# GpSimd's first maximum over partitions placed among its constants, and the order of two weights' scales on VectorE

**Profile.** How to read it: one execution, slowest core, us unless ns; L and a number is a source line. 1 busy time by engine, 2 the same in 40 slices (tenths; PEclk the granted TensorE clock), 3 DMA queues, 4 the chain that set the end, 5 groups by cost and what they waited for, 6 DMA issues and landing times.

```text
span 622.9 us, 10902 instructions
## 1 busy us (share of the span) xinstructions
PE 519.5 (83%) x3766; PEld 409.1 (66%) x3766; DVE 432.0 (69%) x989; ACT 335.2 (54%) x798; POOL 222.3 (36%) x232
## 2 busy tenths in 40 slices
PE   3979971458637999999989989999898988898996
PEld 2757750124225999999988888676565766575785
DVE  4988998999997366666663248566665565554776
ACT  1588715345547677777752473355555464555630
POOL 2110003032224522222214123765665656566610
PEclk9997967667776999999999999998999898998999
DMA  8980000029000000000000101166665566675676
GB/s 270 381 316 0 1 0 0 1 69 282 2 1 1 27 27 27 27 28 26 2 3 1 51 22 28 47 176 180 185 176 170 163 189 189 175 194 164 202 303 222
DMA packets 43898, 67.38 MB, mean 108 GB/s; under 512 B 11022, under 2 KB 27015, under 8 KB 43716
## 3 DMA queue, kind: packets, MB, share of 16 engines
q1 hardware_dynamic: 36868, 64.62, 33.4%
q0 software_dynamic: 6976, 2.07, 1.6%
HBM read 66.81 MB, written 17.20 MB: 135 GB/s over the span
## 4 chain that ended last, share of the span: by engine, by line
PE 37%; DVE 22%; issue 18%; POOL 12%; ACT 5%; DMA 5%; SPq 1%; POOLq 0%; DVEq 0%; ACTq 0%; another core or an unknown queue 0%
POOL region L694 6%; POOL y_rows L703 5%; PE ps L964 5%; PE ps L743 5%; PE ps L745 5%; PE ps L744 4%; PE ps L750 4%; DMA region<-y_rows 3%; PE ps L921 3%; PE ps L954 2%; PE ps L936 2%; DVE region L1748 2%; PE ps L1117 2%; DVE region L1759 1%; DVE region L1734 1%
## 5 line engine op out<-in xcount | busy, mean ns | idle before, releaser
L1117 PE MATMUL ps<-region 128*128 128x352 f32 x256 | 92.8, 487 | 6.4 <-ACT region L1453 4.0
L703 POOL DMA_INDIRECT y_rows<-region x60 | 62.5, 1041 | 51.8 <-ACT region L1445 36.9
L694 POOL DMA_INDIRECT region<-x_rows,region x64 | 68.0, 1062 | 20.2 <-issue 18.0
L743 PE MATMUL ps<-nTh,high 128*128 128x272 f32 (+2 forms) x248 | 73.7, 297 | 0.4 <-ACT region L1381 0.4
L744 PE MATMUL ps<-nTl,high 128*128 128x272 f32 (+2 forms) x248 | 71.1, 287 | 0.0
L1804 DVE TENSOR_TENSOR region<-ps,region 32x136 f32<-32x136 f32 x128 | 38.1, 297 | 39.0 <-PE ps L921 37.5
L1468 ACT ACTIVATE high<-region 88x512 fp32r<-88x512 f32 x64 | 40.4, 631 | 41.3 <-PE ps L745 22.4
L1117 PEld LDWEIGHTS ps<-region 128*128 128x128 f32 x256 | 45.6, 199 | 24.1 <-ACT region L1453 5.6
L653 POOL COPY region<-region 32x544 f32<-32x544 f32 x32 | 26.4, 825 | 94.9 <-DVE region L1823 93.4
L1952 DVE SCALAR_TENSOR_TENSOR region<-region,ps 128x176 f32<-128x176 f32 x64 | 25.4, 396 | 49.6 <-ACT region L1458 22.5
L745 PE MATMUL ps<-nTh,pairs_low 128*128 128x272 f32 x192 | 55.0, 287 | 0.0
(11 more groups left out here) (265 smaller groups left out, 1364.0 us busy)
## 6 DMA issues: line engine op xcount, KB each, us to landing
region<-moe_w SPq DMA_DIRECT2D x64, 352.0 KB
region<-moe_w SPq DMA_DIRECT2D x64, 176.0 KB
y_rows<-zrow SPq DMA_DIRECT2D x1, 6528.0 KB, 26.3
region<-y_rows SPq DMA_DIRECT2D x8, 768.0 KB, 10.2
region<-wqkv SPq DMA_DIRECT2D x8, 384.0 KB, 3.1
region<-ffn_w SPq DMA_DIRECT2D x2, 1024.0 KB, 8.1
region<-patches SPq DMA_DIRECT2D x3, 384.0 KB, 8.3
region<-patches SPq DMA_DIRECT2D x1, 1152.0 KB, 10.7
```

Of the source, the lines that this page charges most:

```text
L694: nc.gpsimd.indirect_dma_start(out=xb[m8], out_offset=None, in_=x_rows, in_offset=bass.IndirectOffsetOnAxis(ap=sloti[:, at:at + 1], axis=0 ...
L703: nc.gpsimd.indirect_dma_start(out=y_rows, out_offset=bass.IndirectOffsetOnAxis(ap=sld[m8], axis=0), in_=yb[m], in_offset=None, bounds_che ...
L743: nc.tensor.matmul(out, parts_a[0], parts_b[0], start=first, stop=False)
L1117: mm = nc.tensor.matmul(ps[:, 2 + m % 2, 0:2 * EI], xbT[m % 2][:, c, :], w13[m][:, c, :], start=(c == 0), stop=(c == DC - 1))
```

**Starting point.**

| what | value |
|---|---|
| median of 3 runs | 623.94 us (622.04 to 626.12) |
| the profiled execution, its own time | 624.79 us |
| span of its trace | 622.9 us |
| mean granted clock of TensorE | 0.914 |
| busy: PE, DVE, ACT, POOL | 519.5, 432.0, 335.2, 222.3 us |
| chain that ended last: PE, DVE, issue, POOL | 37%, 22%, 18%, 12% |
| DMA engines from 4 to 45 us | busy 9 tenths |

**Computes.**

```python
def fake_quant_nvfp4(x, global_scale):
    xb = x.reshape(sh[:-1] + (sh[-1] // BLOCK, BLOCK))
    amax = jnp.max(jnp.abs(xb), axis=-1, keepdims=True)
    sc = jnp.clip(amax / FP4_MAX * global_scale, 0.0, FP8_MAX)
    sc8 = sc.astype(jnp.float8_e4m3fn).astype(jnp.float32)
    dq = sc8 / global_scale
    a = jnp.clip(jnp.abs(xb) / safe_dq, 0.0, FP4_MAX)
    q = jnp.sign(xb) * _FP4_VALS[jnp.digitize(a, _FP4_MIDS)]
    return (q * dq).reshape(sh)

def nvfp4_linear(x, w, s_in):
    s_w = FP8_MAX * FP4_MAX / jnp.max(jnp.abs(w))      # one maximum over the whole weight
    xq, wq = fake_quant_nvfp4(x, s_in), fake_quant_nvfp4(w, s_w)
    return jnp.einsum('bsh,oh->bso', xq, wq)
```

**Patch.** On GpSimd, `largest(0)` is moved from behind the constants to a place ahead of the identity's affine select; `largest(1)` stays where it was, behind the mask and the IOTA. On VectorE, the first weight's scales are put ahead of the second weight's maxima, and the divisions are taken out of `weight_scales` and written at its calls.

```diff
@@ GpSimd
             nc.gpsimd.memset(cls_row[0:1, 1:2], 1.0).then_inc(s_const, 1)
+            def largest(m):
+
+                pool.wait_ge(s_wmx, m + 1)
+                nc.gpsimd.partition_all_reduce(wmx_all[:, m:m + 1], wmx[:, m:m + 1], P, RMAX).then_inc(s_wmxa, 1)
+
+            largest(0)
             nc.gpsimd.affine_select(out=ident[:, :], in_=ident[:, :], compare_op=ALU.not_equal, fill=1.0, base=0,
                                     pattern=[[-1, P]], channel_multiplier=1).then_inc(s_ident, 1)
...
-            def largest(m):
-
-                pool.wait_ge(s_wmx, m + 1)
-                nc.gpsimd.partition_all_reduce(wmx_all[:, m:m + 1], wmx[:, m:m + 1], P, RMAX).then_inc(s_wmxa, 1)
-
-            largest(0)
             largest(1)
@@ VectorE, weight_scales
-                link(block_scales(wam[:, m, :], [wsc[:, i, :] for i in range(3)], wscm, wscb[0] if m == 2 else wscb[m][:, 0:NBW], m, m == 2))
-                weight_divide(wraw[m], wsc[:, 2, :], m).then_inc(s_wdiv, 1)
+                return block_scales(wam[:, m, :], [wsc[:, i, :] for i in range(3)], wscm, wscb[0] if m == 2 else wscb[m][:, 0:NBW], m, m == 2)
@@ VectorE
             weight_maxima(0)
+            scaled = mark(weight_scales(0))
             weight_maxima(1)
-            weight_scales(0)
-            weight_scales(1)
+            after(scaled)
+            weight_divide(wraw[0], wsc[:, 2, :], 0).then_inc(s_wdiv, 1)
+            link(weight_scales(1))
+            weight_divide(wraw[1], wsc[:, 2, :], 1).then_inc(s_wdiv, 1)
             round_weight(0)
@@ VectorE, later
                 if o == 0:
-                    weight_scales(2)
+                    link(weight_scales(2))
+                    weight_divide(wraw[2], wsc[:, 2, :], 2).then_inc(s_wdiv, 1)
```

**Estimate beforehand.** Bound by TensorE until 40 us, then by waits through ScalarE and VectorE. Gain about zero; added switches cost 11 or 4 us after slack, leaning long with a little off: 9.3 us, giving 633.2 us, range 627 to 637 us.

**Outcome.** The edit cost 1.4% of the run time.

| | before | after |
|---|---|---|
| median of 10 runs each, interleaved | 624.23 us (622.04 to 626.12) | 632.74 us (629.59 to 634.67) |
| span of the trace | 622.9 us | 631.4 us |
| mean granted clock of TensorE | 0.914 | 0.916 |
| busy: PE, DVE, ACT, POOL | 519.5, 432.0, 335.2, 222.3 us | 515.0, 430.7, 335.3, 223.5 us |

The ratio is 1.0135, 95% interval 1.0109 to 1.016: 8.5 us slower. No engine has much more work to do (GpSimd 1.2 us more, the most of all), and the mean granted clock is the same within 0.002; the time is a wait.

The account below looks back on a forecast made before the run.

Parts of the forecast that it names:

- The main cause: GpSimd, IOTA between the first two maxima: if IOTA needs other code, two more code switches; slower by over 1% given 0.75.
- The gain: GpSimd's first maximum ends near 11.4 us, 2.4 us earlier, ahead of a point where VectorE isn't awaited: about zero.
- the shortening of VectorE's work: VectorE, from the earlier first maximum: some 1.4 us less, off the path since ScalarE's norm follows its own squares.
- the second load: GpSimd, code switch between IOTA and the second maximum: taken as 9.3 us, like the one ahead of IOTA.
- the long figure: 9.3 us for each added GpSimd switch, because the DMA engines are as busy there as in the 9.26 us case.
- The two priced cases: Second maximum ends at 32.6 us, or 25.6 us with switches of 5.8 us; VectorE 11 or 4 us later.
- The allowance that was taken off: A little taken off the long case's 11 us delay, leaving 9.3 us.
- The slack: The mixing at 49.70 us had waited 0.45 us for ScalarE; only that much of VectorE's delay is absorbed.

**Why the prediction was right, and which term was off.**

- **The main cause was named.** The kernel became 8.5 us slower (632.74 against 624.23 us, ratio 1.0135) because GpSimd's IOTA now stands between its first two maxima over partitions. With that one IOTA moved ahead of the first maximum, and all else of the change kept, the kernel took 624.26 us beside 624.81 us for the one before. With the IOTA put between the maxima of the old kernel, VectorE untouched, it took 631.45 us. The Trainium skill, page GPSIMD Engine Reference, section 2.1 Instruction dispatch, says that the first call to a freshly loaded kernel pays a load of about 6 us "with no visible profile instruction". The 5.8 to 6.6 us ahead of later maxima (nine cases in six traces) agree with it; the 8.69 and 9.13 us ahead of IOTA under DMA traffic are more.
- **How the trace of before told it.** A maximum whose input was there at 10.83 us and that started at 13.47 us, behind 9.26 us of "issue"; another behind 5.80 us of "issue"; and none of this where one maximum followed another. That affine select and memset run under the maximum's code was in the same trace, since they followed it at once. That IOTA doesn't was inferred, and held.
- **The gain was put at about zero, and was.** The forecast had the first maximum end near 11.4 us; it ended at 11.48 us. It put the shortening of VectorE's work at 1.4 us; with the IOTA ahead of both maxima VectorE's second scales started 0.6 us earlier, of which 0.2 us came from an earlier arrival of the weight. That term was too large, but it lies off the path, as was forecast: the mixing waits for ScalarE, and ScalarE for TensorE's last tile. The 0.25 us by which the mixing came earlier are those by which TensorE had begun earlier (9.72 against 9.96 us).
- **The step that was off is a term of the sum: the second load.** The forecast took 9.3 us, from the 9.26 us ahead of the first maximum in the trace of before, for both loads and had the second maximum end at 32.6 us, VectorE 11.4 us behind and the kernel 11 us later, then took a little off, to 9.3 us. The first added load measured 9.13 us, the second 6.19 us; the maximum ended at 29.20 us and VectorE was 8.00 us behind. The forecast's reason for the long figure, that the DMA engines are busy, did not hold for the second: at 373 GB/s the load ahead of IOTA was long, and at 381 GB/s right behind it the one ahead of the maximum was as short as in a quiet stretch (6.19 and 5.97 us against 5.95 and 6.46 us). The two priced cases, 11 and 4 us, lay on both sides of the 8.5 us. The allowance that was taken off, without a row behind it, brought the total to 9.3 us, near the measurement; that closeness is luck.
- **The slack was right.** Of 8.00 us, 0.45 us was to be absorbed ahead of the mixing, which leaves 7.55 us; it started 7.47 us later, and TensorE's last transposes of the experts' rows 7.3 us later. The rest of the kernel absorbed next to nothing of it. The remaining 1.2 us to the 8.5 us of the two spans lie in the last 30 us, and can't be told from the 4 to 5 us by which executions of one kernel differ.
- **VectorE's new order is not the main cause, but depends on the early maximum.** With it alone, and GpSimd's program as before, the kernel took 627.41 us beside 624.81 us (ratio 1.0036, 1.0002 to 1.0071), a loss of 0.1 to 4.4 us. VectorE then waited 4.41 us for the first maximum. In its one trace 1.5 us of the delay came from a longer first load (10.76 us against 9.26 us); whether that is chance stays open.

**What to carry to other kernels.**

Sort GpSimd's program by the code that its operations need, before sorting it by who waits: an operation of 0.16 us in the wrong place cost two loads of 6 to 9 us. The built program shows the reloads before anything runs; here there were five before the change and six after it. In the profile such a load is idle time of GpSimd that is given to "issue", ahead of the first operation of a kind, or to that operation's input where it came shortly before; the first reload of the program was the exception, with 0.3 us ahead of an affine select or an IOTA. Their number alone says little: three of them, put where GpSimd had nothing awaited, cost nothing in the one run, so what counts is whether someone waits for what stands behind them. And before moving work forward to make it earlier, look at whether its consumer waits for it at all: here the early maximum, with the IOTA out of its way, was worth nothing at the mixing, where the paths meet.

**What the runs showed of the hardware.**

- Idle time ahead of the first maximum of the program, where the load and not the input came last: 8.89, 9.22, 9.26 and 10.76 us in four traces. In a fifth, with IOTA moved ahead, it was 9.24 us, which the profile gives to VectorE although VectorE's result had been there for 0.8 us. Ahead of later maxima the idle time is 5.8 to 6.6 us. Why the first is longer was not tried.
- The load ahead of IOTA took 8.69 and 9.13 us in the early stretch with DMA traffic and 6.85 and 7.38 us in a quiet one; the later loads ahead of a maximum showed no such difference. That the traffic is the cause is not shown, as the two stretches differ in other things too. The DMA engines' record has no packet of the loads themselves: in the run with three loads in a quiet stretch none at all from 49.5 to 56.4 us, the time of the 6.85 us.
- A maximum over partitions of one column took 0.35 to 0.38 us, also beside VectorE's one-input TENSOR_REDUCE (at 13.47 us in the kernel before, the reduce running from 12.95 to 15.24 us). It took 2.31 us where it started 0.19 us behind VectorE's two-input TENSOR_TENSOR (L1559, 2.28 us) and ended right behind it: at 20.59 us behind 20.37 us with the IOTA moved ahead, and at 23.75 us behind 23.53 us with VectorE's part alone. It cost VectorE 0.24 to 0.25 us of waiting ahead of the second scales. In four traces the third maximum ran into the end of another two-input TENSOR_TENSOR; it took 0.54 to 0.72 us and ended 0.24 to 0.25 us behind it. The Trainium skill, page GPSIMD Engine Reference, section 8 Key points, says that GpSimd shares its SBUF interfaces with VectorE, with contention where VectorE has two SBUF inputs. These six cases agree. One does not: in the changed kernel the third maximum started at 57.22 us, 0.05 us behind a SCALAR_TENSOR_TENSOR of VectorE with both inputs in SBUF (L1637), and took 0.38 us. What tells the two apart was not tried.
